# Key bias added on VectorE behind the prologue, and all key tiles projected ahead of the output projection

## The edit

Behind the prologue the bias matmul is gone. VectorE (key_rows) adds a row tile bk_all, bk on all partitions, while it takes the keys out of PSUM into k_sb, so the bank is free after that. ScalarE makes exp(min(k, 0)) in exp_k and relu(k) in k_sb, both out of SBUF, and GpSimd (make_k) adds the two. The prologue, which makes the keys of halves 0 and 1, keeps the matmul. The key tiles 1, 2 and 3 of half n + 2 stand behind attend 1, attend 3 and the turning of the attention rows; feed_2 of half n - 2 and the second query projection stand behind the output projection. exp_q has new places, so that making z waits for the first query chunk alone. The order on ScalarE, VectorE and GpSimd follows. bk is loaded a second time, on all partitions. Left out of the diff below are bk_last's new place and the argument bias=True in the prologue's calls.

```diff
@@ -163,7 +163,7 @@
         c1_parts = sb("c1_parts", [P, EC, 2], F32R)
         b1_lo = sb("b1_lo", [P, HC])
         bk_parts = sb("bk_parts", [P, E], F32R)
-        bk_last = sb("bk_last", [2, E])
+        bk_all = sb("bk_all", [P, E])
         row_sign = sb("row_sign", [2, 1])
         bv_all = sb("bv_all", [P, E])
         bo_all = sb("bo_all", [P, E])
@@ -200,7 +200,12 @@
         x_bo = sb("x_bo", [P, 2, NT, E])
         y1 = sb("y1", [P, NT, E])
         z = sb("z", [P, NT, E])
-        exp_q = z[:].rearrange("p t e -> p (t e)").rearrange("p (c s) -> p c s", c=EC)
+
+        def exp_q(h, c):
+
+            rows = z[:, 2:4] if h.n < 2 and c == 1 else attn[:, 0:2] if c == 1 else z[:, 0:2]
+            return rows.rearrange("p t e -> p (t e)")
+
         ht_hi, ht_lo = at_hi, at_lo
         g = sb("g", [P, HC, TOK])
         g_hi = sb("g_hi", [P, 2, HC, TOK], F32R)
...
@@ -268,6 +274,8 @@
         exp_q_made = sem("exp_q_made")
         q_made = sem("q_made")
         exp_k_made = sem("exp_k_made")
+        v_taken = sem("v_taken")
+        k_made = sem("k_made")
         state_summed = sem("state_summed")
         state_step = sem("state_step")
         kv_made = sem("kv_made")
@@ -388,6 +396,11 @@
                     rows = pool.tensor_tensor(x_bo[:, h.par, t], x_bo[:, h.par, t], bo_all[:], ALU.add)
                 rows.then_inc(x_bo_made, 1)
 
+            def make_k(h, t):
+
+                pool.wait_ge(exp_k_made, h.at(NT, t + 1))
+                pool.tensor_tensor(k_sb[:, t], exp_k[:, t % 2], k_sb[:, t], ALU.add).then_inc(k_made, 1)
+
             pool.wait_ge(rows_loaded, 48)
             rows_plus_bo(Half(0))
             rows_plus_bo(Half(1))
@@ -465,7 +478,12 @@
                                        ALU.add).then_inc(x1_e_made, 1)
 
             def half(h):
+                if h.n < NH - 2:
+                    for t in range(3):
+                        make_k(h.ahead(2), t)
                 power1(h)
+                if h.n < NH - 2:
+                    make_k(h.ahead(2), 3)
                 pool.wait_ge(r1_made, h.at(4, 4))
                 if h.n >= 1:
                     power2(h.ahead(-1))
@@ -549,7 +567,7 @@
                         k += 1
                 mm.then_inc(f_filled, 1)
 
-            def project_kv(t, mu, xt_hi=xt_hi, xt_lo=xt_lo, first=False):
+            def project_kv(t, mu, xt_hi=xt_hi, xt_lo=xt_lo, first=False, bias=False):
 
                 u, bank = mu.take()
                 after(pe, m_drained, u - 1)
@@ -558,17 +576,20 @@
                     if first and w is wkv_lo:
                         pe.wait_ge(w_lo_made, 2)
                     for ec in range(EC):
-                        pe.matmul(M[bank][:], xt[:, ec, t * P:t * P + P], w[:, ec], start=(k == 0), stop=False)
+                        mm = pe.matmul(M[bank][:], xt[:, ec, t * P:t * P + P], w[:, ec], start=(k == 0),
+                                       stop=(not bias and k == 3 * EC - 1))
                         k += 1
                 if first:
                     pe.wait_ge(prep, PREP_BK)
-                pe.matmul(M[bank][:, 0:E], ones_r[:], bk_parts[:], start=False, stop=True).then_inc(m_filled, 1)
-
-            def sum_state(h, kv_drained, tiles=range(NT)):
+                if bias:
+                    mm = pe.matmul(M[bank][:, 0:E], ones_r[:], bk_parts[:], start=False, stop=True)
+                mm.then_inc(m_filled, 1)
+
+            def sum_state(h, keys_made, count, tiles=range(NT)):
 
                 if h.par == 0 and h.n >= 2 and 0 in tiles:
                     pe.wait_ge(kv_made, (h.n // 2) * 2 * EC + 2 * EC * h.lap)
-                pe.wait_ge(m_drained, kv_drained)
+                pe.wait_ge(keys_made, count)
                 for t in tiles:
                     for c in range(EC):
                         first = h.par == 0 and t == 0
...
@@ -735,17 +756,13 @@
                     project_kv(0, mu)
                 attend(h, 0, tu)
                 attend(h, 1, tu)
-                if h.n == 0:
+                if near:
                     project_kv(1, mu)
-                if h.n >= 2:
-                    feed_2(h.ahead(-2), NT - 1, mu)
                 attend(h, 2, tu)
                 attend(h, 3, tu)
                 attn_drained = tu.first + tu.k
-                if near and h.n >= 1:
-                    project_kv(1, mu)
                 if near:
-                    first_keys_drained = mu.first + mu.k
+                    project_kv(2, mu)
                 if h.n == 0:
                     w1_times_c1(tu)
                 pe.wait_ge(t_drained, attn_drained)
@@ -753,27 +770,27 @@
                     turn(tu, [(t, attn[:, t, c * P:c * P + P]) for t in range(NT)])
                 a_turned = tu.first + tu.k
                 if near:
-                    project_q(h.ahead(2), 1, fu)
+                    project_kv(3, mu)
                 if late:
                     turn_gelu(h.ahead(-1), 1, 0, tu)
                 pe.wait_ge(t_drained, a_turned)
                 if h.n == 0:
                     pe.wait_ge(w_lo_made, 3)
                 project_o(tu)
+                if h.n >= 2:
+                    feed_2(h.ahead(-2), NT - 1, mu)
                 if late:
                     for t in range(1, NT):
                         turn_gelu(h.ahead(-1), 1, t, tu)
                 if near:
-                    for t in range(2, NT):
-                        project_kv(t, mu)
-                    kv_drained = mu.first + mu.k
+                    project_q(h.ahead(2), 1, fu)
                 if h.n == 0:
                     rows_u, rows_bank = tu.ahead(EC)
                     pe.wait_ge(t_drained, rows_u - 2)
                     pe.wait_ge(prep, PREP_TERN2)
                     w2_times_rows(rows_bank, range(0, HC // 2))
                 if near:
-                    sum_state(h.ahead(2), first_keys_drained, range(0, 2))
+                    sum_state(h.ahead(2), k_made, h.at(NT, 2), range(0, 2))
                 h_turned = turn_z(h, tu)
                 if late:
                     feed_2(h.ahead(-1), 0, mu)
@@ -781,7 +798,7 @@
                     tu.take()
                     w2_times_rows(rows_bank, range(HC // 2, HC)).then_inc(t_filled, 1)
                 if near:
-                    sum_state(h.ahead(2), kv_drained, range(2, NT))
+                    sum_state(h.ahead(2), k_made, h.at(NT, NT), range(2, NT))
                 pe.wait_ge(t_drained, h_turned)
                 for j in range(HC):
                     feed_1(h, j, fu)
@@ -876,18 +893,32 @@
                 u, bank = fu.take()
                 act.wait_ge(f_filled, u + 1)
                 after(act, q_made, h.ahead(-1).at(EC, c + 1))
-                act.activation(exp_q[:, c], F[bank][:], ACT.Relu, scale=-1.0,
+                act.activation(exp_q(h, c), F[bank][:], ACT.Relu, scale=-1.0,
                                bias=minus_bq[:, c:c + 1]).then_inc(relu_q_made, 1)
                 act.wait_ge(relu_q_made, h.at(EC, c + 1))
-                act.activation(exp_q[:, c], exp_q[:, c], ACT.Exp, scale=-1.0).then_inc(exp_q_made, 1)
-
-            def keys_values(h, t, mu):
+                act.activation(exp_q(h, c), exp_q(h, c), ACT.Exp, scale=-1.0).then_inc(exp_q_made, 1)
+
+            def take_values(h, t, mu):
                 u, bank = mu.take()
                 act.wait_ge(m_filled, u + 1)
                 act.activation(v_sb[:, t, :, 0:P], M[bank][:, E:2 * E].rearrange("p (c m) -> p c m", c=EC),
-                               ACT.Identity)
+                               ACT.Identity).then_inc(v_taken, 1)
+                return u
+
+            def exp_keys(h, t, u):
+
+                act.wait_ge(m_drained, u + 1)
+                after(act, k_made, h.ahead(-2).at(NT, t - 1))
+                act.activation(exp_k[:, t % 2], k_sb[:, t], ACT.Relu, scale=-1.0).then_inc(relu_k_made, 1)
+                act.wait_ge(relu_k_made, h.at(NT, t + 1))
+                act.activation(k_sb[:, t], k_sb[:, t], ACT.Relu)
+                act.activation(exp_k[:, t % 2], exp_k[:, t % 2], ACT.Exp, scale=-1.0).then_inc(exp_k_made, 1)
+
+            def keys_values(h, t, mu):
+
+                u = take_values(h, t, mu)
                 after(act, m_drained, u - 1)
-                act.activation(exp_k[:, t % 2], M[bank][:, 0:E], ACT.Relu, scale=-1.0,
+                act.activation(exp_k[:, t % 2], M[u % 2][:, 0:E], ACT.Relu, scale=-1.0,
                                bias=ones[:, 0:1]).then_inc(relu_k_made, 1)
                 act.wait_ge(relu_k_made, h.at(NT, t + 1))
                 act.activation(exp_k[:, t % 2], exp_k[:, t % 2], ACT.Exp, scale=-1.0).then_inc(exp_k_made, 1)
@@ -916,6 +947,7 @@
 
             act.dma_start(wq_raw, wq).then_inc(w_loaded[0], 16)
             act.dma_start(vec[:], vectors).then_inc(vec_loaded, 16)
+            act.dma_start(bk_all[:], bk.rearrange("(a e) -> a e", a=1).to_broadcast([P, E])).then_inc(bk_loaded, 16)
```

(62 more changed lines are left out.)

## The computation

```python
q = elu(x @ Wq.T + bq) + 1
k = elu(x @ Wk.T + bk) + 1          # the change concerns bk and the order of this
v = x @ Wv.T + bv
KV = einsum('bhsd,bhsm->bhmd', k, v)
Z = 1 / (einsum('bhsd,bhd->bhs', q, k.sum(axis=2)) + 1e-6)
attn = einsum('bhsd,bhmd,bhs->bshm', q, KV, Z)
x = layernorm(x + attn @ Wo.T + bo)
h = layernorm(x) ; h = gelu(h @ quant(w1).T + b1) ; h = layernorm(h)
x = layernorm(x + h @ quant(w2).T + b2)
```

## Baseline

| what | us |
|---|---|
| median of 3 runs | 608.68 (608.46 to 608.71) |
| the profiled execution: its time, its span | 609.05, 607.3 |
| TensorE busy, of the span | 591.5 (97%) |
| VectorE, ScalarE, GpSimd busy | 524.2 (86%), 385.5, 386.1 |
| one odd half, 222.8 to 258.8 us: TensorE, VectorE, ScalarE, GpSimd busy | 36.00, 33.29, 24.09, 24.98 |
| one even half, 186.87 to 222.8 us: the same | 35.93, 30.30, 24.01, 24.94 |
| bias matmuls (L565): 64, each as shown | 0.279 |
| make_k on VectorE (L1056), 128x256 | 0.411 |
| make_q on VectorE (L1049), 128x512 | 0.743 |
| statistics of one gelu part (L1102), 128x512 | 0.686 |
| relu and exp of the keys on ScalarE (L890, L893) | 0.473, 0.417 |

### One profiled run, no edit

The page is one execution under the profiler, slowest core; times in us unless marked ns, Lnnn a source line. Parts: engine busy times, 40 slices in busy tenths (PEclk is TensorE's granted clock), DMA queues, the critical chain, the costliest instruction groups (busy, mean ns, idle before and its releaser), DMA issues.

```text
span 607.3 us, 12200 instructions
## 1 busy us (share of the span) xinstructions
PE 591.5 (97%) x3898; PEld 527.7 (87%) x3898; DVE 524.2 (86%) x1342; ACT 385.5 (63%) x660; POOL 386.1 (64%) x553
## 2 busy tenths in 40 slices
PE   9999899999999999999999999999999999999995
PEld 7787798989989899998989989898998989897785
DVE  4896988878998889879898789987898898888997
ACT  6647758475776847667684775857477584714661
POOL 1505249185693957659395774939578394898483
PEclk9999999999999999999999999999999999999999
DMA  8400111102102030110302011020200101000002
GB/s 317 146 16 35 36 36 37 35 2 71 35 1 104 0 104 0 69 35 0 104 0 104 0 43 61 0 104 0 88 15 16 56 1 70 1 36 2 36 1 105
DMA packets 8673, 29.09 MB, mean 48 GB/s; under 512 B 1090, under 2 KB 1732, under 8 KB 8388
## 3 DMA queue, kind: packets, MB, share of 16 engines
q1 hardware_dynamic: 8352, 28.45, 13.4%
q10 hardware_dynamic: 292, 0.28, 0.1%
HBM read 20.33 MB, written 8.39 MB: 47 GB/s over the span
## 4 chain that ended last, share of the span: by engine, by line
PE 86%; DVE 8%; ACT 2%; issue 1%; POOL 1%; DMA 1%; POOLq 0%; DVEq 0%
PE F L626 17%; PE M L647 17%; PE M L561 14%; PE T L523 11%; PE T L602 7%; PE F L547 6%; PE T L590 5%; PE state L576 4%; PE T L534 2%; DVE g_lo L1183 2%; PE M L565 1%; DVE st L1102 1%; DVE abs_part L1236 1%; DMA xt_raw<-in_x_turned 1%; DVE y L1160 1%
## 5 line engine op out<-in xcount | busy, mean ns | idle before, releaser
L900 ACT ACTIVATE g<-F,b_all,step 128x512 f32<-128x512 f32 x128 | 99.5, 778 | 51.6 <-PE F L626 51.1
L1183 DVE SCALAR_TENSOR_TENSOR g_lo<-g,vec,g_hi 128x512 fp32r<-128x512 f32 x128 | 114.1, 894 | 19.9 <-ACT g_hi L905 19.0
L647 PE MATMUL M<-w_t,g_hi 128*128 128x256 f32 x496 | 124.8, 289 | 1.2 <-DVE g_lo L1183 0.6
L647 PE MATMUL M<-w_t,g_lo 128*128 128x256 f32 x496 | 121.5, 281 | 0.0
L626 PE MATMUL F<-at_hi,w_t 128*128 128x512 f32 x240 | 100.2, 417 | 0.5 <-ACT g L900 0.5
L647 PEld LDWEIGHTS M<-w_t,g_hi 128*128 128x128 f32 x496 | 93.3, 188 | 3.4 <-DVE g_lo L1183 1.0
L626 PE MATMUL F<-at_lo,w_t 128*128 128x512 f32 x240 | 95.0, 396 | 0.0
L647 PEld LDWEIGHTS M<-w_t,g_lo 128*128 128x128 f32 x496 | 93.6, 189 | 1.2
L444 POOL TENSOR_TENSOR r<-var,minus_half 128x4 f32<-128x4 f32 x16 | 16.7, 1045 | 118.2 <-DVE var L1136 118.2
L905 ACT ACTIVATE g_hi<-g,vec 128x512 fp32r<-128x512 f32 x128 | 89.7, 713 | 0.0
L1102 DVE BATCH_NORM_STATS2 st<-T 128x6 f32<-128x512 f32 x128 | 87.0, 686 | 1.1 <-PE T L523 1.1
(11 more groups left out here) (190 smaller groups left out, 1462.5 us busy)
## 6 DMA issues: line engine op xcount, KB each, us to landing
x_bo<-in_x SPq DMA_DIRECT2D x16, 512.0 KB, 3.3
xt_raw<-in_x_turned SPq DMA_DIRECT2D x15, 512.0 KB, 3.8
out<-y SPq DMA_DIRECT2D x15, 512.0 KB, 2.9
g<-in_w SPq DMA_DIRECT2D x2, 1024.0 KB, 8.8
xt_raw<-in_x_turned SPq DMA_DIRECT2D x2, 256.0 KB, 4.0
attn<-in_wkv SPq DMA_DIRECT2D x1, 512.0 KB, 5.0
y<-in_wq ACTq DMA_DIRECT2D x1, 256.0 KB, 4.0
y<-in_wo SPq DMA_DIRECT2D x1, 256.0 KB, 10.1
```

The source lines that it names most:

```text
L647: mm = pe.matmul(rows[:, 0:E], part[:, h.par, j, t * P:t * P + P], w2_t[:, j], start=(j == 0 and part is g_hi), stop=(j == HC - 1 and part ...
L900: act.activation(g[:, j], F[bank][:], ACT.Gelu, scale=step[:, 0:1], bias=b1_all[:, j:j + 1]).then_inc(gelu_made, 1)
L1183: dve.scalar_tensor_tensor(g_lo[:, h.par, j], g[:, j], vcol("g2", j), f32(g_hi[:, h.par, j]), ALU.mult, ALU.subtract).then_inc(g_lo_made, 1)
```

## Expected

TensorE was taken to bound the kernel where the change acts: 608.7 - 6.7 (bias matmuls) + 2.5 (VectorE late) + 0.3 (load) = 604.8, put at 604.2 us as time saved may absorb part of the waits; range 601.6 to 608.0.

## Timing with the edit

About level: a run takes 0.37% more time than it did.

The kernel after takes 611.21 us (median of 5 runs, 610.95 to 611.50); the kernel before took 608.71 beside it. The ratio is 1.0037, with a 95% interval of 1.0026 to 1.0048: slower by 0.4%, where 604.2 us, faster, had been forecast. The loss is small, but it is clear of the noise.

A forecast was written before the change was run, and what follows sets the result against it.

The forecast's parts named there:

- TensorE as the bound, and 0.12 us for a matmul: Repeated halves: the chain of waits is TensorE alone, 35.9 to 36.0 us a half; each bias matmul costs 0.12 us there.
- The saving taken as 56 times that price, 6.7 us: Four bias matmuls removed from TensorE's path in each of 14 halves behind the prologue pair, 56 x 0.12 = 6.7 us.
- The other TensorE work is only put in another order.: TensorE's work other than the removed bias matmuls is merely reordered; no cost of its own was charged.
- The longer load at the start: 0.3 us: At the kernel's start, the longer load of the key bias may cost 0.3 us.
- VectorE late in odd halves: 2.5 us: VectorE about 0.9 us later; TensorE waits 0.3 us for y2's bank, 0.1 at turning attention rows; seven odd halves, about 2.5.
- ScalarE's second relu and GpSimd's additions: ScalarE gets a second relu, GpSimd four additions of about 1 us; both engines have idle time for them.
- The strongest way to the other side: Low parts come after feed_1's place every half, pushing the loop 0.6 us or more, 14 x 0.6 = 8.4; 610.5 us; slower: 0.09.
- The range: For the whole kernel's time: 601.6 to 608.0 us around the forecast 604.2 us.

## Afterwards

### Why the prediction was wrong

**The main cause.** The change takes 6.7 us off TensorE's work, by the forecast's price of 0.12 us for a bias matmul, but about 9 us come back. Part of it comes from VectorE in the repeated halves, where it stands 0.67 us idle for ScalarE's exp of the second query chunk and is then late for TensorE in odd halves; the rest is lost while the pipeline starts, by the load of bk on all partitions beside the first weights and by the new order of work in half 0. With two passes of the y2 statistics moved into VectorE's idle 0.67 us the kernel took 2.7 us less than the kernel after; with the key tiles and the second query projection of half 0 in the old order, 2.1 us less; with the load of bk issued late, 1.5 us less; with all three, 605.13 us, 5.9 us less than after and faster than before (ratio 0.9940). Some 3 us more are lost at the start and in halves 0 to 2 in ways that these mends do not reach. No single one of the three makes the kernel clearly faster than before: it was the sum that turned the sign. Of the 9 us the forecast had charged 2.8, 2.5 for VectorE and 0.3 for the load. Not in it were the order in half 0 (2.1), 1.2 more for the load, and the 3 us at the start and in halves 0 to 2.

**TensorE as the bound, and 0.12 us for a matmul.** Right for the repeated halves. Four matmuls at 0.12 us are 0.48; where nothing waits, a half takes 35.48 us instead of 35.94. The shown length of 0.28 us would have been more than twice too much.

**The saving taken as 56 times that price, 6.7 us.** Wrong. The price was read in a repeated half and was charged to all 14. From the feed_1 of half 0 to that of half 1 the kernel after takes 34.61 us instead of 34.26, and to that of half 2 36.35 instead of 35.96, although each has 0.48 less to do. With the three mends these stay at 34.64 and 36.35. In half 1 there is no feed_2 of half n - 2 yet, so between the output projection and z it lacks the 1.92 us of work that was put there in the place of two key tiles; its turning of z takes 1.9 us of TensorE's time where it took 0.8. In half 2 the second pair of attends takes 1.5 us where it took 0.8. The waits of TensorE's weight loads in the kernel after, first from the feed_1 of half 0 to that of half 1, then in the next stretch, name VectorE for both:

```profile
PEld T L552 <- DVE st L1142: 0.5, 1, 0.5
PEld T L552 <- DVE z L1189: 0.4, 2, 0.2
```

```profile
PEld T L611 <- DVE attn L1134: 0.4, 1, 0.4
```

The kernel before waits for neither there. No mend of these was tried, so how much of the 1.7 us (0.48 + 0.35 and 0.48 + 0.39) they explain is not shown. Even where the schedule is full, a shorter TensorE does not give its whole gain by itself: the kernel before without the bias matmuls, and with nothing in their place, won 2.8 us.

**"The other TensorE work is only put in another order."** This is the step that failed. Order is free only where TensorE never waits, and in half 0 it waits. There the path from the attention rows on is attention, its output projection, the layer norm, z and feed_1, and the key tiles were what filled its gaps. A key tile moved ahead of that path adds its length, 1.4 us, and took with it a wait behind a weight pass on VectorE: the attention rows turned 3.8 us later than before, of which 1.7 came from the late start. The work missing behind the output projection showed up as a wait for z of about 1.2 us. The forecast's rows were all from an odd half of the loop, and it charged the new order nothing but VectorE's lateness there. With the old order in half 0 alone, and ScalarE taking the values of both late key tiles ahead of their exponentials, z started 2.0 us sooner and the kernel took 2.1 us less. (With each tile's values taken behind the exponentials of the tile before, z waited 1.51 us for them, and feed_1 won only 0.3 us.)

**The longer load at the start: 0.3 us.** Mis-sized; issuing it late gave back 1.5. Between 5 and 10 us of the span the kernel before moved 424 GB/s, with the transfer engines full; with the new load it was 306 GB/s there, and the weights of keys and values landed after 7.0 us instead of 5.0. The load was issued by ScalarE and those weights by SyncE, which did not keep them apart. The Trainium skill, page "DMA: Bandwidth & Descriptors", section "Issuing engines are not separate DMA queues", says that transfers started by different engines run on the same 16 DMA engines and interleave; this trace agrees, as the load from ScalarE held up the one from SyncE. All of this is ahead of the first half, on a path that has no slack, so it is never won back: issued late, the load let the first half start at 31.6 us instead of 32.9, and the end moved by about as much (1.2 us at the feed_1 of half 14, 1.5 in the time). The weights still landed after 5.9 us then, so not all of the 2 us is this load's.

**VectorE late in odd halves: 2.5 us.** Right that VectorE is late there and costs TensorE a wait for y2's bank; the total is near in part by luck. The low parts were forecast 0.15 us ahead of feed_1 and were 0.24 ahead. The waits of TensorE were forecast at 0.3 us for y2's bank and 0.1 at the turning of the rows, over seven odd halves, which makes 2.8 us and not 2.5. y2's bank cost 0.33. The turning of the rows is no part of the loss of odd halves: its wait of 0.3 us stands in the stretch from an even half as well, which took 35.48 us. What had been left out is a wait for the gelu statistics at the end of feed_1, 0.22 us. A stretch from an odd half takes 0.55 to 0.58 us more than one from an even half, but in four halves, and 0.3 in a fifth, not in seven; filling VectorE's idle time gave 2.7 us in all. ScalarE's second relu and GpSimd's additions cost nothing, as forecast: with both unchanged, filling VectorE's idle time brought every stretch between the feed_1 of half 2 and that of half 12 to 35.3 to 35.5 us.

**The strongest way to the other side.** The sign came out that way, but not by that mechanism. Low parts that come too late were to push feed_1 by 0.6 us in every half, to 610.5 us (608.7 - 6.7 + 8.4 makes 610.4). The low parts were in time in every repeated half. 611.2 is near that number by other causes, which is luck.

**The range.** It reached to 608.0 us and had no room for the kernel's start, since it was built from the repeated halves alone.

What stays open: the 1.7 us of halves 1 and 2; the 0.4 us by which the first half starts late even with bk issued late; and about 0.6 us in half 0 where the output projection waits for the low parts of the attention rows. With half 0 in the old order that projection starts at 44.10 us, 3.2 behind the turning, against 2.7 before. VectorE's timeline there shows its take of key tile 1, 0.42 us behind a stand of 0.35 for ScalarE, between the attention rows and their low parts; in the kernel before it came behind them. That this is the whole of it was not tried.

### What to carry to other kernels

Before a saving per iteration is multiplied, look at the first iterations and the prologue by themselves: a pipeline that is full in its loop is bound by latency while it fills, and there moved work adds its whole length or leaves its gap open. An operation taken from a saturated engine is worth its full price only if the engine behind it is not just in time; look at how early each of its results was, and at which iteration has no idle time to catch up: here y2 was done 0.42 us ahead of its reader before, and held it up by 0.24 us after, in odd halves alone. A load among the first ones can cost more than its own bytes, by the load that it delays.

### What the runs showed of the hardware

With a row of 1 KB loaded on all 128 partitions, 128 KB in all, the 512 KB load beside it landed after 7.0 us. It landed after 5.9 us with that row issued behind the first loads of x, and after 5.0 us in the kernel before, without it. So 1.1 us of the 2.0 go with the load beside it; the rest stays open. At the 424 GB/s that the kernel before moved between 5 and 10 us, 128 KB are 0.3 us, which is what had been forecast. With the row loaded early the rate was 306 GB/s there, with it issued late 416. Why such a load is so dear, by its packets of 1 KB (the kernel's second dynamic queue has 144 packets and 0.13 MB more) or by all of them reading one row, was not separated.
